# An attention block and a routed expert layer on one core: the output projection in three fp32r passes, routing weights turned by VectorE, low halves of the gate/up weights ahead in the early steps, and a last step cut into three tiles and one

### What is the reference?

```python
def attn(x):
    Q, K = relu(x @ Wq.T + bq), relu(x @ Wk.T + bk)     # split into 16 heads of 16
    V = x @ Wv.T + bv
    Q, K = Q * decay, K * decay                         # decay = exp(-pos / 512)
    out = Q @ (K.T @ V) / (Q @ K.sum(tokens) + 1e-6)    # per head
    return out @ Wo.T + bo

def ffn(x):
    probs = softmax(x @ gate_w.T)
    top_w, top_i = top_k(probs, 8); top_w /= top_w.sum()
    comb = scatter(top_w at top_i)                      # tokens x 32
    glu = silu(x @ gate_proj[e]) * (x @ up_proj[e])     # for every e
    return sum_e comb[:, e] * (glu @ down_proj[e])

x = x + layernorm(attn(layernorm(x)))
x = x + layernorm(ffn(layernorm(x)))
```

### What does the change do?

The output projection gets split operands: the weight is centered and split into woH (ScalarE) and woL (VectorE), the turned attention output into oH (ScalarE) and oL (VectorE), and three products stand in the place of one. The means of the weight are taken earlier on ScalarE, between the first and the second tile of keys of batch 0. TensorE no longer turns the routing weights: VectorE transposes them in blocks of 32 by 32, and the routing product takes its tokens with a stride of four so that the rows come out in order. GpSimd's order of low halves in the first steps is altered. In the last step the gated product is made in two pieces (three tiles, then one), in buffers of its own; the gate product comes ahead of the transposes of the sums; three tiles of output are then finished ahead of the fourth, and the last normalization covers one tile in the place of two.

```diff
+LAST_TILES = (0, 1, 2), (3,)
...
+        last_gluH, last_gluL = zH[:, 0, 0, :], zL[:, 0, 0, :]
...
+            def store(b):
+                sp.dma_start(comb_rows[b].rearrange("e (q f) -> q e f", q=4),
+                             comb_turned[:, b, :]).then_inc(comb_stored, 16)
...
-                sp.wait_ge(combT_ready, b + 1)
-                sp.dma_start(comb_rows[b], combT[:, b, :]).then_inc(comb_stored, 16)
+                sp.wait_ge(turned_ready, b + 1)
+                store(b)
                 sp.wait_ge(comb_stored, 16 * (b + 1))
                 for n in range(len(ROUNDS) - 2):
                     spread(b, n)
-                if b == 0:
-                    sp.wait_ge(att_psum, banks_done(ATT_BANKS, 1, TILES - 1))
                 spread(b, len(ROUNDS) - 2)
...
-            for s in range(8):
+            low_gu(2, 0, 2)
+            low_gu(3, 1, 3)
+            low_dn(1, 1, 1)
+            low_gu(4, 0, 4)
+            low_dn(2, 0, 2)
+            low_gu(5, 1, 5)
+            low_dn(3, 1, 3)
+            low_dn(4, 0, 4)
+            for s in range(4, 8):
...
-            def projection(b, tiles=range(TILES)):
-                pe.wait_ge(wo_centered, KD)
+            def projected(b, t):
+                c = t * D_MODEL % 512 if ATT_BANKS[b].count(ATT_BANKS[b][t]) > 1 else 0
+                return bank(ATT_BANKS[b][t])[:, c:c + D_MODEL]
+            def projection(b, tiles):
+                pe.wait_ge(woH_ready, KD)
+                pe.wait_ge(woL_ready, KD)
                 for t in tiles:
-                    pe.wait_ge(oT_ready, KD * b + t // 2 + 1 if WIDE[b] else KD * (b + 1))
-                    c = t * D_MODEL % 512 if ATT_BANKS[b].count(ATT_BANKS[b][t]) > 1 else 0
+                    turned_parts = KD * b + t // 2 + 1 if WIDE[b] else KD * (b + 1)
+                    pe.wait_ge(oH_ready, turned_parts)
+                    pe.wait_ge(oL_ready, turned_parts)
                     for k in range(KD):
-                        mm = product(bank(ATT_BANKS[b][t])[:, c:c + D_MODEL],
-                                     qT[:, b, k, t * P:(t + 1) * P], w_att[:, k, QKV:], k == 0, k == KD - 1)
+                        oH, oL = (z[:, b, k, t * P:(t + 1) * P] for z in (zH, zL))
+                        for n, (o, w) in enumerate(((oH, woH), (oH, woL), (oL, woH))):
+                            mm = product(projected(b, t), o, w[:, k, :], k + n == 0, k == KD - 1 and n == 2)
                     if last_in_bank(ATT_BANKS, b, t):
                         mm.then_inc(att_psum, 1)
@@ -521,15 +542,9 @@
                 for t in range(TILES):
                     for n, (z, k) in enumerate(itertools.product((zH, zL), range(KD))):
                         mm = product(bank(BANK_LOGITS[b])[:, 2 * t * EXPERTS:2 * (t + 1) * EXPERTS],
-                                     z[:, b, k, t * P:(t + 1) * P], gw[:, k, :], n == 0, n == 2 * KD - 1)
+                                     z[:, b, k, :].rearrange("p (i t) -> p t i", t=TILES)[:, t], gw[:, k, :],
+                                     n == 0, n == 2 * KD - 1)
                 mm.then_inc(logits_psum, 1)
-            def turn_weights(b):
-                pe.wait_ge(comb_ready, b + 1)
-                for t in range(TILES):
-                    mm = nc.tensor.transpose(bank(BANK_COMB)[0:EXPERTS, t * P:(t + 1) * P], comb[:, b, t, :], ident)
-                mm.then_inc(combT_psum, 1)
...
-            def rows_down(j, s, stop=False):
-                high, low = (lastH, lastL) if stop else (dnH[:, j, :], dnL[:, j, :])
+            def rows_down(j, s, n):
                 pe.wait_ge(dnL_ready, s + 1)
                 pe.wait_ge(gluL_ready, s + 1)
-                for t in range(TILES):
+                for t in LAST_TILES[n]:
                     c = slice(t * P, (t + 1) * P)
-                    for n, (g, d) in enumerate(((gluH, high), (gluH, low), (gluL, high))):
-                        mm = nc.tensor.matmul(row_bank(t), g[:, j, c], d, start=False, stop=stop and n == 2,
+                    for g, d in ((gluH, dnH), (gluH, dnL), (gluL, dnH)):
+                        nc.tensor.matmul(row_bank(t), g[:, j, c], d[:, j, :], start=False, stop=False, skip_group_check=True)
+            def last_rows(n):
+                pe.wait_ge(dnL_ready, STEPS)
+                pe.wait_ge(gluL_ready, STEPS + n)
+                for t in LAST_TILES[n]:
+                    c = slice(t * P, (t + 1) * P)
+                    for g, d in ((last_gluH, lastH), (last_gluH, lastL), (last_gluL, lastH)):
+                        mm = nc.tensor.matmul(row_bank(t), g[:, c], d, start=False, stop=d is lastH and g is last_gluL,
                                               skip_group_check=True)
-                    if stop:
-                        mm.then_inc(moe_psum, 1)
-                if not stop:
-                    mm.then_inc(down_psum, 1)
+                    mm.then_inc(moe_psum, 1)
...
             turn_rows(0)
-            projection(0)
-            keys_values(1, range(1, 3))
+            keys_values(1, range(1, 2))
+            projection(0, range(TILES))
+            keys_values(1, range(2, 3))
...
             gate(0, 1, 1)
-            turn_weights(0)
             pe.wait_ge(shifted_ready, 1)
             up(0, 1, 1)
-            projection(1, range(2))
-            pe.wait_ge(combT_ready, 1)
-            projection(1, range(2, TILES))
+            projection(1, range(TILES))
             gate_up(0, 0, 2, first_product)
...
-            turn_weights(1)
...
             gate_up(1, 0, STEPS - 2)
+            gate(1, 1, STEPS - 1)
             turn_sums()
-            gate_up(1, 1, STEPS - 1)
-            rows_down(1, STEPS - 3)
-            rows_down(0, STEPS - 2)
-            rows_down(1, STEPS - 1, stop=True)
+            up(1, 1, STEPS - 1)
+            for n in range(len(LAST_TILES)):
+                rows_down(1, STEPS - 3, n)
+                rows_down(0, STEPS - 2, n)
+                last_rows(n)
...
-            def center_output_weights():
+            def negative_mean(n, row):
+                nc.scalar.activation(att[:, 0, n, :], row, ACT.Copy, scale=-1.0 / D_MODEL,
+                                     accum_out=wo_mean[:, n:n + 1]).then_inc(wo_summed, 1)
+            def output_means():
                 act.wait_ge(wo_in, 16)
-                act.wait_ge(bias_in, 16)
-                rows_out = [w_att[:, k, QKV:] for k in range(KD)] + [bias_sb[:, 2 * D_MODEL:]]
-                for n, row in enumerate(rows_out):
-                    nc.scalar.activation(squares[:, n, :], row, ACT.Copy, scale=-1.0 / D_MODEL,
-                                         accum_out=wo_mean[:, n:n + 1]).then_inc(wo_summed, 1)
-                for n, row in enumerate(rows_out):
-                    act.wait_ge(wo_summed, n + 1)
-                    nc.scalar.activation(row, row, ACT.Identity, bias=wo_mean[:, n:n + 1]
-                                         ).then_inc(wo_centered if n < KD else bo_centered, 1)
+                for k in range(KD):
+                    negative_mean(k, w_att[:, k, QKV:])
+            def high_output_weights():
+                for k in range(KD):
+                    act.wait_ge(wo_summed, k + 1)
+                    nc.scalar.activation(woH[:, k, :], w_att[:, k, QKV:], ACT.Identity,
+                                         bias=wo_mean[:, k:k + 1]).then_inc(woH_ready, 1)
+            def center_output_bias():
+                bo = bias_sb[:, 2 * D_MODEL:]
+                negative_mean(KD, bo)
+                act.wait_ge(wo_summed, KD + 1)
+                nc.scalar.activation(bo, bo, ACT.Identity, bias=wo_mean[:, KD:KD + 1]).then_inc(bo_centered, 1)
...
-            def weights_turned(b):
-                act.wait_ge(combT_psum, b + 1)
-                nc.scalar.copy(combT[:, b, :], bank(BANK_COMB)[0:EXPERTS, :]).then_inc(combT_ready, 1)
...
+            def last_silu():
+                act.wait_ge(gate_psum, STEPS)
+                act.wait_ge(gluL_ready, STEPS - 2)
+                for tiles in LAST_TILES:
+                    c = slice(tiles[0] * P, (tiles[-1] + 1) * P)
+                    nc.scalar.activation(glu[:, 1, c], bank(BANK_G + 1)[:, c], ACT.Silu).then_inc(silu_ready, 1)
+            def last_high_glu():
+                for n, tiles in enumerate(LAST_TILES):
+                    c = slice(tiles[0] * P, (tiles[-1] + 1) * P)
+                    act.wait_ge(glu_ready, STEPS + n)
+                    nc.scalar.copy(last_gluH[:, c], glu[:, 1, c]).then_inc(gluH_ready, 1)
...
-            keys(0)
+            keys(0, range(1))
+            act.wait_ge(bias_in, 16)
+            output_means()
+            keys(0, range(1, TILES))
+            high_output_weights()
             ln_apply(LN_IN[2], y_sb[:, 1], rows(x_sb, 1), y_back)
             queries(0)
             out_turned(zH, 1, BANK_TURNED_Y, yT_psum, yH_ready, wide=True)
             act.wait_ge(ffn_in[0], 16)
             split_gu(0, 0, 0)
-            center_output_weights()
```

(128 more changed lines are left out.)

### What did one profiled run look like?

One profiled execution on the slowest core, in us unless ns is written; L12 is line 12 of the kernel. 1 busy time (PEld: TensorE's weight loads), 2 busy tenths in 40 slices (PEclk: granted clock), 3 DMA queues, 4 the chain that ended last, 5 costly groups with the idle time before them and its releaser, 6 DMA issues.

```text
span 255.4 us, 3821 instructions
## 1 busy us (share of the span) xinstructions
PE 246.7 (97%) x1168; PEld 201.9 (79%) x1168; DVE 172.6 (68%) x341; ACT 137.9 (54%) x272; POOL 126.2 (49%) x113
## 2 busy tenths in 40 slices
PE   7999999999999999999999999999999999999991
PEld 2688889886888888878888888888888888888880
DVE  3768658378798767586656658976666566666645
ACT  3568681825665564585555445555555554545432
POOL 1422311227657555446565537656574756556512
PEclk9999999999999999999999999999999999999997
DMA  6999910164000000000004700110000000000002
GB/s 206 350 429 422 423 71 3 37 193 108 0 3 1 0 0 3 0 0 0 1 3 126 205 8 3 42 42 0 0 0 0 0 0 0 0 0 0 0 3 82
DMA packets 7709, 17.64 MB, mean 69 GB/s; under 512 B 1488, under 2 KB 4688, under 8 KB 6928
## 3 DMA queue, kind: packets, MB, share of 16 engines
q1 hardware_dynamic: 7424, 17.22, 19.2%
q10 hardware_dynamic: 272, 0.26, 0.3%
HBM read 16.29 MB, written 1.18 MB: 68 GB/s over the span
## 4 chain that ended last, share of the span: by engine, by line
PE 84%; DVE 7%; ACT 3%; DMA 2%; issue 1%; POOLq 0%; DVEq 0%; POOL 0%; SPq 0%; ACTq 0%
PE psum L408 49%; PE psum L397 32%; DVE split L1128 2%; PE psum L423 2%; DMA w_att<-in_w_qkvo 2%; ACT split L803 1%; PE psum L590 1%; DVE stats L949 1%; DVE y_sb L1030 1%; DVE glu L1138 1%; DVE glu L1134 1%; DVE glu L1152 1%; ACT L787 1%; POOLq L54 0%; PE psum L531 0%
## 5 line engine op out<-in xcount | busy, mean ns | idle before, releaser
L341 POOL TENSOR_TENSOR guL<-w_raw,guH 128x512 fp32r<-128x512 f32 x48 | 64.1, 1336 | 81.9 <-ACT guH L770 81.9
L408 PE MATMUL psum<-zH,guH 128*128 128x512 f32 x192 | 75.5, 393 | 0.0
L408 PE MATMUL psum<-zH,guL 128*128 128x512 f32 x192 | 74.8, 389 | 0.0
L397 PE MATMUL psum<-split 128*128 128x512 f32 x270 | 69.3, 391 | 0.8 <-DVE split L1128 0.8
L1128 DVE TENSOR_TENSOR split<-glu,split 128x512 fp32r<-128x512 f32 x48 | 49.5, 1032 | 28.0 <-ACT split L803 27.9
L345 POOL TENSOR_TENSOR split<-w_raw,split 128x256 fp32r<-128x256 f32 x47 | 50.4, 1072 | 21.0 <-ACT split L775 21.0
L397 PEld LDWEIGHTS psum<-split 128*128 128x128 f32 x270 | 50.2, 188 | 12.5 <-DVE split L1128 1.7
L408 PE MATMUL psum<-zL,guH 128*128 128x512 f32 x192 | 59.2, 389 | 0.0
L803 ACT CAST split<-glu 128x512 fp32r<-128x512 f32 x48 | 29.8, 622 | 32.0 <-DVE glu L1138 23.9
L770 ACT CAST guH<-w_raw 128x512 fp32r<-128x512 f32 (+1 forms) x48 | 29.8, 622 | 24.8 <-PE psum L408 24.8
L797 ACT ACTIVATE glu<-psum 128x512 f32<-128x512 f32 x48 | 28.6, 597 | 27.1 <-PE psum L408 18.4
(11 more groups left out here) (115 smaller groups left out, 196.3 us busy)
## 6 DMA issues: line engine op xcount, KB each, us to landing
w_raw<-in_ffn_w SPq DMA_DIRECT2D x6, 1536.0 KB, 16.4
turned<-comb_rows SPq DMA_DIRECT2D x12, 128.0 KB, 3.0
kv<-comb_rows SPq DMA_DIRECT2D x12, 128.0 KB, 3.1
w_att<-in_w_qkvo SPq DMA_DIRECT2D x4, 256.0 KB, 4.8
out<-att SPq DMA_DIRECT2D x8, 128.0 KB, 1.8
x_sb<-in_x SPq DMA_DIRECT2D x3, 256.0 KB, 5.0
turned<-comb_rows SPq DMA_DIRECT2D x8, 64.0 KB, 2.0
kv<-comb_rows SPq DMA_DIRECT2D x8, 64.0 KB, 2.1
```

Source lines behind the costliest of these rows:

```text
L341: nc.gpsimd.tensor_tensor(guL[:, j, :], w_raw[:, c, 0:GU], guH[:, j, :], ALU.subtract).then_inc(guL_ready, 1)
L397: return nc.tensor.matmul(dst, lhs, rhs, start=start, stop=stop)
L408: mm = nc.tensor.matmul(dst, a, right[second], start=start and n == 0, stop=stop and n == last)
```

### How long did it take before?

| what | value |
| --- | --- |
| median of the timed runs | 257.92 us |
| the profiled execution's own time | 257.43 us |
| its span in the trace | 255.4 us |
| TensorE busy | 246.7 us, 97% |
| VectorE, ScalarE, GpSimd busy | 68%, 54%, 49% |
| share of TensorE in the chain that ended last | 84% |
| granted TensorE clock, mean | 0.993 |
| longest waits of TensorE on VectorE's low half of the gated product | 0.8 us in two waits |
| statistics of the last two output tiles (VectorE) | 0.76 us for both |

### What happened to the run time?

Change in run time: +0.8%.

The kernel after the change takes 259.57 us (median of five runs, 259.28 to 261.06); the kernel before takes 257.80 us (median of five, 257.42 to 257.98) beside it. The ratio is 1.008, with a 95% interval of 1.0056 to 1.0105. I had forecast 255.5 us.

A forecast was written before the change was run, and what follows sets the result against it. The prediction took TensorE to bound the kernel and summed gains of 1.0 + 0.7 + 1.0 = 2.7 us, less 0.3 us for new waits, to forecast 255.5 us, with a range of 253.7 to 257.3.

The forecast's parts named there:

- TensorE bounds the kernel: Whole kernel: TensorE is busy for 246.7 of 255.4 us, so savings on its stream or the tail behind it pay.
- The projection in three passes: Output projection: 24 fp32r products replace eight fp32 ones of 3.34 us, saving about 0.5 us a batch, 1.0 in all.
- The turning of the routing weights: Routing weights' transposes leave TensorE's stream: 0.35 us in the first batch, about as much in the second, about 0.7 us.
- The end: Behind the last product VectorE normalizes one tile, not two: about 0.8 us, plus about 0.2 us of stall: 1.0 us.
- a short stall ahead of the last products: TensorE's stall before the last products, which start right behind the low half ending at 248.03: should go, about 0.2 us.
- New waits: Projection waits for VectorE's new low halves, two of about 0.69 us per batch: 0.3 us taken off the gains.
- The three gains: Projection 1.0 us, turning of the routing weights 0.7 us and the end 1.0 us, together 2.7 us.
- The rival that I named for a slower end: Early VectorE and ScalarE work (low halves, weight's means) holds TensorE some 3.5 us, giving 258.7 us; slower had chance 0.11.

### Why was the prediction wrong?

**The main cause.** The kernel got slower because the routing product reads its stationary operand at a stride of four fp32 tokens, 16 bytes, since the change. With that stride alone undone the changed kernel took 254.46 us in place of 259.57; with that stride alone added the kernel before took 264.35 us in place of 257.79. The load of 128 by 128 weights grew from 191 to 326 ns, the 16 routing matmuls of a batch from 1.79 to 3.73 us in the first batch and from 1.70 to 3.53 in the second, all on TensorE's stream, and behind them the granted clock fell to 0.50 for some 3 us, which cost another 1.53 and 1.62 us in the profiled run. Over the medians the stride costs 5.11 us (259.57 less 254.46): the slower products are 3.77 us of it, and the other 1.3 us are about the price of one fall of the clock.

**The step that failed.** The prediction added up what the change takes off TensorE's stream. It took the turning of the routing weights off it, but left out what had to change so that VectorE's blocks of 32 by 32 come out in token order: the routing product now reads every fourth token. The sum had no term for it, as if a matmul's price were its columns alone. The term is 3.77 us of slower loads and, in the profiled run, 3.15 us of half clock. Even the 3.77 us alone are more than the 3.3 us that the rest of the change gains.

**TensorE bounds the kernel.** The prediction said that a change pays by what it takes off TensorE's stream and off the tail behind it. This held for the loss too: the strided products and the half clock cost 6.92 us in the profiled run, the rest of the change gained about 3.3 us, and the run was 3.63 us slower.

**The projection in three passes, forecast at 1.0 us.** It gave 0.86 us: 2.87 and 2.88 us for the two batches in place of 3.34 and 3.27.

**The turning of the routing weights, forecast at 0.7 us.** It gave about 0.9 us. In the first batch the stretch from the second gate product to the projection fell from 3.29 (44.98 to 48.27) to 2.84 us (48.57 to 51.41), and in the second batch the changed kernel's lag (by how much later the same matmul starts than in the trace of before) fell from 4.83 to 4.36 us there.

**The end, forecast at 1.0 us.** One tile in the place of two is normalized behind the last product, and a short stall ahead of the last products was to go. The tail behind the last product fell from 5.57 to 4.91 us, and TensorE's lag from 4.36 to 4.16 us over the last steps: 0.86 us together.

**New waits, forecast at 0.3 us.** The prediction had the projection wait for VectorE's new low halves. TensorE waits elsewhere: it is idle 0.39 us ahead of the state products of the second batch, on VectorE's keys and values. By the starts the price is 0.54 us: the product ahead of them starts 0.53 us earlier than in the trace of before (33.89 and 34.42), the state products 0.01 us later (34.89 and 34.88). Place and size were both missed.

**What I had not counted.** The kernel before has two waits of TensorE on VectorE's low half of the gated product, 0.53 us at 61.84 and 0.26 us at 114.21, and neither is in the trace of after. The second lay around the second batch's softmax, and the lag fell from 5.52 to 4.83 us there; the code of the change also moves this softmax on VectorE behind that low half, which the description of the change leaves out. At the first, where GpSimd's low halves are reordered, the lag fell by 0.2 us (the kernel without the stride) to 0.5 us (the changed kernel), and TensorE now waits there on GpSimd's low half of the down weights, 0.63 and 0.35 us. No run took these parts one by one.

**The size of the rest.** Without the stride the kernel gains 3.3 us where my sum had 2.7 less 0.3. The three gains that I had forecast at 2.7 us came to about 2.6; the surplus came from the waits that I had not counted. That 254.46 us lie within the range of 253.7 to 257.3 therefore rests in part on gains that were not in the sum. The rival that I named for a slower end, early work of VectorE and ScalarE holding TensorE for 3.5 us, didn't occur beyond the 0.54 us above; the kernel got slower by another way.

**What stays open.** The profiled run of the change shows both falls of the clock; its other four runs were 1.4 to 1.8 us shorter at a higher mean clock (0.990 to 0.992 against 0.986), which fits one fall less, but there is no trace of them. Why the clock falls around one strided product and not around another isn't shown either.

### What carries over to other kernels?

When a transposition is moved to another engine, look for the operand whose access pattern pays for it: here a pattern in one matmul operand cost 3.8 us of loads and, in the profiled run, 3.15 us of clock, against 0.9 us for the transposes saved. Keep a stationary operand of four-byte elements contiguous or at a stride of at most two elements, if a layout allows it (191 and 196 ns a load here, 326 at four), and read the LDWEIGHTS row beside the MATMUL row for narrow products. A slow stretch of TensorE can cost more behind it than in it: with the stride put into the kernel before, the second routing product took 1.83 us longer and the 18 matmuls behind it 2.72 us. So look at the granted clock of the stretch that follows.

### What was not expected of the hardware?

The granted clock fell to 0.50 at the end of the first routing product although TensorE never waited in it: the profile counts it as busy without a gap (3.73 us busy of 3.73). In one run with contiguous tokens and every routing matmul made twice, the product was about as long (3.58 us), and the clock stayed at 1.00. The Trainium skill, page "TensorE: Matmul & The Clock Gate", Part 1, says that a block watches how busy TensorE is and halves its clock when it isn't; the trace agrees in that the clock fell behind products at half their usual rate and not behind twice as many at the full rate. A busy row of the profile doesn't tell the two apart. The price of the stride is a step, too: 191, 196 and 326 ns for a load at strides of one, two and four elements.
